# Order of hidden groups, form of the third layer and place of the decays in the layer 0 expert stage of a four-layer recurrent kernel

**Profile.** How to read it: one execution, slowest core, us unless ns; L and a number is a source line. 1 busy time by engine, 2 the same in 40 slices (tenths; PEclk the granted TensorE clock), 3 DMA queues, 4 the chain that set the end, 5 groups by cost and what they waited for, 6 DMA issues and landing times. The chain is left out here.

```text
span 2643.9 us, 30512 instructions
## 1 busy us (share of the span) xinstructions
PE 2168.4 (82%) x11396; PEld 1030.3 (39%) x11396; DVE 1635.4 (62%) x2357; ACT 1081.1 (41%) x1310; POOL 288.8 (11%) x395
## 2 busy tenths in 40 slices
PE   6287787757999997799797977576699999958997
PEld 3166666531333331344473432364123333233443
DVE  3544544438888883555465556976688888643333
ACT  2454554430666666222132221002246666813333
POOL 1422222320000000000000000600200000000000
PEclk7688888885999998799797987756689999967999
DMA  4333333113222211000000000000222222010000
GB/s 139 97 100 109 96 114 114 58 33 35 25 29 34 29 21 31 28 0 0 27 1 1 0 0 0 0 2 1 24 27 28 32 32 29 9 52 8 9 0 16
DMA packets 50611, 92.14 MB, mean 35 GB/s; under 512 B 18224, under 2 KB 28208, under 8 KB 46736
## 3 DMA queue, kind: packets, MB, share of 16 engines
q1 hardware_dynamic: 43648, 81.51, 14.4%
q0 software_dynamic: 2496, 5.13, 0.5%
q10 hardware_dynamic: 4320, 3.55, 0.4%
HBM read 60.52 MB, written 9.21 MB: 26 GB/s over the span
## 5 line engine op out<-in xcount | busy, mean ns | idle before, releaser
L1212 DVE TENSOR_REDUCE scratch<-psum 128x1 f32<-128x512 f32 x1024 | 683.1, 691 | 93.8 <-PE psum L1151 83.5
L1275 ACT ACTIVATE slots<-psum 128x1024 f32<-128x1024 f32 x512 | 524.2, 1024 | 338.8 <-PE psum L1163 334.0
L1151 PE MATMUL psum<-slots 96*128 96x512 bf16 x1024 | 426.4, 418 | 45.4 <-DMA slots<-experts 30.3
L1130 PE MATMUL psum<-slots 128*32 128x256 f32 x4096 | 325.9, 391 | 1.8 <-ACT slots L1275 1.7
L1163 PE MATMUL psum<-slots 99*128 99x512 bf16 x1024 | 309.1, 383 | 0.0
L1151 PEld LDWEIGHTS psum<-slots 96*128 96x128 bf16 x1024 | 99.1, 97 | 353.5 <-DVE scratch L1212 237.5
L791 PE MATMUL psum<-slots,experts 128*128 128x256 f32 x920 | 218.8, 395 | 0.0
L791 PEld LDWEIGHTS psum<-slots,experts 128*128 128x128 f32 x920 | 180.3, 201 | 31.9 <-issue 5.0
L1130 PEld LDWEIGHTS psum<-slots 128*32 128x32 f32 x4096 | 81.2, 108 | 218.8 <-issue 201.1
L1888 DVE TENSOR_TENSOR slots<-slots 128x2048 f32<-128x2048 f32 x32 | 73.4, 2292 | 150.1 <-ACT slots L1880 150.1
L863 ACT ACTIVATE slots<-psum,experts 128x256 f32<-128x256 f32 x184 | 82.5, 473 | 199.4 <-PE psum L791 199.0
(11 more groups left out here) (287 smaller groups left out, 2605.2 us busy)
## 6 DMA issues: line engine op xcount, KB each, us to landing
experts<-experts_in SPq DMA_DIRECT2D x23, 1026.0 KB, 5.1
slots<-experts SPq DMA_DIRECT2D x384, 48.0 KB
experts<-experts_in SPq DMA_DIRECT2D x23, 320.0 KB, 2.9
experts<-experts_in SPq DMA_DIRECT2D x23, 258.0 KB, 2.8
slots<-scratch SPq DMA_DIRECT2D x256, 1.5 KB
slots<-slots SPq DMA_DIRECT2D x128, 32.0 KB
experts<-experts_in SPq DMA_DIRECT2D x8, 512.0 KB, 4.7
experts<-experts_in SPq DMA_DIRECT2D x1, 3072.0 KB, 10.0
```

The lines of the kernel that those rows point to most:

```text
L1130: last = nc.tensor.matmul(kit.bank(6 + c)[32 * j:32 * j + 32, at:at + CH // 2], v[:, KT * b + t, h // 2 * 2:h // 2 * 2 + 2, :], probs[:, ( ...
L1151: nc.tensor.matmul(kit.bank(c), qs[0:PAIR_ROWS, r, t * P:(t + 1) * P], ks[0:PAIR_ROWS, r, c * CH:(c + 1) * CH], start=True, stop=True).the ...
L1212: nc.vector.tensor_reduce(half_max[:, i % 2, t, c:c + 1], kit.bank(c), AX.X, ALU.max, negate=True).then_inc(maxed, 1)
L1275: nc.scalar.activation(probs[:, u % RING, :], banks_b[u % 2], ACT.Exp, scale=scale).then_inc(exped, 1)
```

**Starting point.**

| what | before |
|---|---|
| median of 3 runs | 2651.59 us |
| lowest to highest | 2646.35 to 2654.5 us |
| the profiled execution | 2645.92 us |
| its span | 2643.9 us |
| TensorE busy | 2168.4 us (82%) |
| VectorE busy | 1635.4 us (62%) |
| ScalarE busy | 1081.1 us (41%) |
| GpSimd busy | 288.8 us (11%) |
| mean granted TensorE clock | 0.864 |

**Computes.**

```python
# scan: b, l, d = 2, 1024, 128 as tiled in the kernel; 16 states
dA = einsum('bld,dn->bldn', delta, A)
dB_u = einsum('bld,bld,bln->bldn', delta, u, B)
dA_cumsum = exp(...)                       # of dA summed from the right
xs = cumsum(dB_u * dA_cumsum, axis=1) / (dA_cumsum + 1e-12)
y = einsum('bldn,bln->bld', xs, C) + u * D
# experts: 8 of them, 2 per token, 128 -> 512 -> 512 -> 128
h = gelu(x @ W1 + b1, approximate=False)
h = gelu(h @ W2 + b2, approximate=False)
out = h @ W3 + b3
```

**Patch.** The first-layer groups of block i and the second-layer groups of block i-1 alternate, beginning with the second layer. Hidden groups have two banks in place of three; bank 2 takes the turned rows and the turned results. The third layer keeps W3 as the stationary operand and streams the 256 rows, so that its result has features on partitions; VectorE adds the bias (now one column) and copies it to SBUF, TensorE transposes it one iteration later, VectorE copies it out, and GpSimd's writes follow that copy. ScalarE computes the decays of the next iteration's steps. The ring of row blocks has seven places instead of five, and the first-layer weights and the rows are fetched at a later count of gelus.

```diff
-PIECES0 = (HID + HB, HB * HID + HB, HB * P + P)
+PIECES0 = (HID + HB, HB * HID + HB, HB * P + 1)
-X_RING = 5
+X_RING = 7
...
-    HIDDEN = 3
+    HIDDEN = 2
...
-                    sp.wait_ge(gelu_done, max(8 * i, 4))
+                    sp.wait_ge(gelu_done, 8 * i + 4)
                     fetch(0, i + 2)
                     fetch_rows(i + 2)
...
+            def turn_results(b):
+                pe.wait_ge(taken, b + 1)
+                if b + 4 >= n_blocks:
+                    pe.wait_ge(rows_ready, b)
+                for h in range(2):
+                    last = nc.tensor.transpose(kit.bank(2)[:, ROWS0 + h * P:ROWS0 + (h + 1) * P], y_block[b % 2][:, h * P:(h + 1) * P],
+                                               kit.c("ident"))
+                last.then_inc(y_turned, 1)
...
             def third(b):
-                pe.wait_ge(x_ready, min(b + 4, n_blocks))
                 if b >= 1:
                     pe.wait_ge(taken, b)
-                for h in range(2):
-                    for k in range(HB):
-                        last = nc.tensor.matmul(kit.bank(3)[:, h * P:(h + 1) * P], second_hidden[b % 2][:, k, h * P:(h + 1) * P],
-                                                w[:, k * P:(k + 1) * P], start=k == 0, stop=k == HB - 1)
+                for k in range(HB):
+                    last = nc.tensor.matmul(kit.bank(3)[:, 0:ROWS0], w[:, k * P:(k + 1) * P], second_hidden[b % 2][:, k],
+                                            start=k == 0, stop=k == HB - 1)
...
-            for i in range(n_blocks + 2):
+            for i in range(n_blocks + 3):
                 for k in scan_steps(i, 0):
                     spread_step(k)
-                if i < n_blocks:
-                    first(i)
                 for m in range(HB):
                     if 1 <= i <= n_blocks:
                         second(i - 1, m)
+                    if i < n_blocks:
+                        first(i, m)
                     if m == 1 and i + 1 < n_blocks:
                         turn_rows(i + 1)
+                    if m == 1 and i >= 3:
+                        turn_results(i - 3)
                 for k in scan_steps(i, 1):
                     spread_step(k)
-                if i >= 2:
+                if 2 <= i < n_blocks + 2:
                     third(i - 2)
...
             for i in range(n_blocks + 2):
-                steps = scan_steps(i, 0) + scan_steps(i, 1)
+                steps = scan_steps(i + 1, 0) + scan_steps(i + 1, 1)
                 if i == 0:
-                    decays(steps)
-                if i < n_blocks:
-                    w = ring[0][i % 2]
-                    for m in range(HB):
-                        gelu(first_hidden[i % 2][:, m], w[:, HID + m:HID + m + 1])
+                    decays(scan_steps(0, 0) + scan_steps(0, 1))
                 for m in range(HB):
                     if 1 <= i <= n_blocks:
                         w = ring[1][(i - 1) % 2]
                         gelu(second_hidden[(i - 1) % 2][:, m], w[:, HB * HID + m:HB * HID + m + 1])
-                    if m == 1 and i > 0 and steps:
+                    if i < n_blocks:
+                        w = ring[0][i % 2]
+                        gelu(first_hidden[i % 2][:, m], w[:, HID + m:HID + m + 1])
+                    if m == 1 and steps:
                         decays(steps)
```

More of the change, by code:

```diff
@@ L723, in experts_and_scan @@
     decay, share = rings[0:3], rings[3:6]
-    work, scan = halves(work_at, 2), halves(scan_at, 1)[0]
+    work, (scan, blocks_at) = halves(work_at, 2), halves(scan_at, 2)
     rows_in = [kit.slot(small_at)[:, r * 2 * TAGGED:(r + 1) * 2 * TAGGED].rearrange("p (h n) -> p h n", n=TAGGED) for r in range(X_RING)]
-    a = X_RING * 2 * TAGGED
-    x_block = [kit.slot(small_at)[:, a + r * ROWS0:a + (r + 1) * ROWS0] for r in range(2)]
+    x_block, y_block = ([blocks_at[:, (a + r) * ROWS0:(a + r + 1) * ROWS0] for r in range(2)] for a in (0, 2))
     rows_out = [kit.scratch[:, CH + r * ROWS0:CH + (r + 1) * ROWS0] for r in range(2)]
@@ L741, in experts_and_scan @@
         hidden, gelu_done, x_turned, x_ready, expert_out, taken = map(st.sem, ("hidden", "gelu", "x_turned", "x_ready", "expert_out", "taken"))
+        y_turned, rows_ready = st.sem("y_turned"), st.sem("rows_ready")
         b_spread, c_spread, decay_ready, share_ready = map(st.sem, ("b", "c", "decay", "share"))
@@ L797, in turn_rows, with first @@
                 pe.wait_ge(rows_landed[b % X_RING], 16 * (b // X_RING + 1))
-                if b >= 4:
-                    pe.wait_ge(taken, b - 3)
+                if b >= 5:
+                    pe.wait_ge(rows_ready, b - 4)
+                elif b >= 1:
+                    pe.wait_ge(x_ready, b)
                 for h in range(2):
-                    last = nc.tensor.transpose(kit.bank(3)[:, h * P:(h + 1) * P], rows_in[b % X_RING][:, h, 0:P], kit.c("ident"))
+                    last = nc.tensor.transpose(kit.bank(2)[:, h * P:(h + 1) * P], rows_in[b % X_RING][:, h, 0:P], kit.c("ident"))
                 last.then_inc(x_turned, 1)
-            def first(b):
+            def turn_results(b):
[6 more added lines that the diff above has]
+                last.then_inc(y_turned, 1)
+            def first(b, m):
                 w = ring[0][b % 2]
-                pe.wait_ge(landed[0][b % 2], 16 * (b // 2 + 1))
-                pe.wait_ge(x_ready, b + 1)
-                for m in range(HB):
-                    hidden_group([(w[:, m * P:(m + 1) * P], x_block[b % 2])])
+                if m == 0:
+                    pe.wait_ge(landed[0][b % 2], 16 * (b // 2 + 1))
+                    pe.wait_ge(x_ready, b + 1)
+                hidden_group([(w[:, m * P:(m + 1) * P], x_block[b % 2])])
             def second(b, m):
@@ L814, in second @@
                     pe.wait_ge(landed[1][b % 2], 16 * (b // 2 + 1))
-                    pe.wait_ge(gelu_done, 8 * b if b else 4)
+                    pe.wait_ge(gelu_done, 8 * b + 4)
                 hidden_group([(w[:, k * HID + m * P:k * HID + (m + 1) * P], first_hidden[b % 2][:, k]) for k in range(HB)])
@@ L916, in take_rows, with take_turned @@
                 dve.wait_ge(x_turned, b + 1)
-                nc.vector.tensor_copy(x_block[b % 2], kit.bank(3)[:, 0:ROWS0]).then_inc(x_ready, 1)
+                nc.vector.tensor_copy(x_block[b % 2], kit.bank(2)[:, 0:ROWS0]).then_inc(x_ready, 1)
             def take_result(b):
                 dve.wait_ge(expert_out, b + 1)
+                nc.vector.tensor_scalar(y_block[b % 2], kit.bank(3)[:, 0:ROWS0], ring[2][b % 2][:, HB * P:HB * P + 1], None,
+                                        ALU.add).then_inc(taken, 1)
+            def take_turned(b):
+                dve.wait_ge(y_turned, b + 1)
                 if b >= 2:
                     dve.wait_ge(arrivals.returned[b % 2], 32 * (b // 2))
-                bias = ring[2][b % 2][:, HB * P:HB * P + P].unsqueeze(1).broadcast_to([P, 2, P])
-                nc.vector.tensor_tensor(rows_out[b % 2].rearrange("p (h n) -> p h n", n=P),
-                                        kit.bank(3)[:, 0:ROWS0].rearrange("p (h n) -> p h n", n=P), bias, ALU.add).then_inc(taken, 1)
+                nc.vector.tensor_copy(rows_out[b % 2], kit.bank(2)[:, ROWS0:2 * ROWS0]).then_inc(rows_ready, 1)
             take_rows(0)
-            for i in range(n_blocks + 2):
+            for i in range(n_blocks + 3):
                 for k in scan_steps(i, 0):
                     scan_step(k)
+                if i >= 3 and i + 1 < n_blocks:
+                    dve.wait_ge(y_turned, i - 2)
                 if i + 1 < n_blocks:
                     take_rows(i + 1)
+                if i >= 3:
+                    take_turned(i - 3)
                 for k in scan_steps(i, 1):
                     scan_step(k)
-                if i >= 2:
+                if 2 <= i < n_blocks + 2:
                     take_result(i - 2)
@@ L947, in give_back @@
             def give_back(b):
-                pool.wait_ge(taken, b + 1)
+                pool.wait_ge(rows_ready, b + 1)
                 for h in range(2):
@@ L952, in give_back @@
                                                  rows_out[b % 2][:, h * P:(h + 1) * P], None).then_inc(arrivals.returned[b % 2], 16)
-            for i in range(n_blocks + 2):
+            for i in range(n_blocks + 3):
                 for k in scan_steps(i, 0) + scan_steps(i, 1):
                     add_step(k)
-                if i >= 2:
-                    give_back(i - 2)
+                if i >= 3:
+                    give_back(i - 3)
 def combine(kit, name, results_dram, top, scale, func, rows_at, dst):
@@ L2126, in expert_weights0 @@
         i["L0_ffn_W1"][e], tiles(column(i["L0_ffn_b1"][e])), tiles(i["L0_ffn_W2"][e]), tiles(column(i["L0_ffn_b2"][e])),
-        tiles(i["L0_ffn_W3"][e]), np.tile(i["L0_ffn_b3"][e], (128, 1))], 1) for e in range(8)])
+        tiles(i["L0_ffn_W3"][e]), column(i["L0_ffn_b3"][e])], 1) for e in range(8)])
 def empty_slots(top, n):
```

**Estimate beforehand.** TensorE was taken as the busiest engine, its idle time spent on VectorE. About 72 us removed against 79 to 90 us of bank waits and some 2 us gave +9 to +20 us: 2663 us, between 2632 and 2685.

**Outcome.** New time over old: 1.0249, so slower.

The changed kernel takes 2717.61 us (median of 4 runs, 2711.73 to 2718.6) against 2650.58 us before: a ratio of 1.0249, 95% interval 1.0227 to 1.0271, or 67 us slower. Its profiled execution took 2711.73 us, with a span of 2709.8 us and a mean granted TensorE clock of 0.855 (0.864 before). The forecast had the side right and the size wrong: 12 us.

What follows compares the result with a forecast made beforehand.

Steps and rivals of the forecast that it cites:

- the side: Whole kernel: slower at chance 0.50, within 0.3% at 0.22, faster at 0.28.
- the new waits: TensorE waiting for a bank during the decays: about 2.9 us 15 times, 5.1 us 7 times, 79 to 90 us.
- the hidden groups' own busy time: First- and second-layer groups in the changed stage: no change in busy time forecast, 0.
- the forecast +9 to +20 us: Sum for the changed stage: about 72 us removed against 79 to 90 us of waits and some 2 us added.
- this line's mean: Third layer before: 368 instructions, 69.2 us, taken to fall to 184 at 0.238 us, 44 us.
- forecast to save 25 us by its form: Third layer: from 69.2 us to 44 us with half the instructions; turning back adds 9 us, net 16 us.
- the 36.5 us before the third layer: TensorE's wait before the third layer: goes entirely with the decays ready and the copy in its own bank.
- the 58.4 us before the spreads of B and C: TensorE's wait before the spreads: half, 29 us, goes; the half from consecutive scan steps stays.
- the turns: Work for TensorE during the decays, with two groups some 3.0 us; if they overlap, the new waits make 90 us.
- the low end: Of the stage's sum of +9 to +20 us, the smaller slowdown was called likelier.
- The way in which the kernel was to end faster: Nearly all the 58.4 us before the spreads go, another 29 us: about 2635 us; chance of faster 0.28.

**Why the prediction was wrong.**

**The cause of the 67 us.** The hidden groups are the groups of matmuls of the first and second layer; ScalarE empties their banks with gelu. The alternating order with two banks leaves TensorE only one pair of them (2.32 us) to do while ScalarE is away computing the decays of the scan, for 4.89 or 7.06 us. TensorE then waits for a free bank, 22 times, and the idle time before the hidden groups rises from 0.0 to 92.8 us. While it waits, the clock granted to it falls to the lower level, and part of the work behind the wait runs at half speed: ten instructions took 3.27 to 4.26 us behind these waits, not 2.32. The hidden groups' busy time rose from 218.8 to 275.0 us with no arithmetic added. These two, +92.8 and +56.2 us, outweigh some 82 us saved elsewhere in the stage, and the kernel ends 67 us later. Filling the waits with matmuls of no use left the waits as long and brought the time from 2717.6 to 2670.6 us.

**The step that failed.** The prediction counted the new waits at their length only and left the hidden groups' own busy time as it was, without a reason. That term was thus zero and measured +56.2 us; added to the forecast +9 to +20 us it gives +65 to +76, around the measured +67. About 40 us of it went when the waits were filled (275.0 to 235.4 us): the ten instructions behind each of the 22 waits took 88.0 us together, and 53.4 us with the waits filled. The other 16 or so were not isolated one by one, but the trace shows where most of them lie. Fourteen uninterrupted runs of twenty instructions took 4.88 us each, against 4.48 us with three banks: some 6 us of short waits between pairs. And the seven runs of twenty behind a wait for a scan step took 49.6 us, where seven uninterrupted ones take 34.2: some 15 us of low clock, against some 8 us in the same place before (eight runs of 24 in 51.3 us, uninterrupted 5.38 us each).

**The clues were in the trace of before.** In that kernel the clock fell during a wait of 4.78 us, and the third layer behind it ran at 0.50 and took 3.75 us, where without a wait it took 1.95. The prediction used this line's mean as if it were the price of its form. The Trainium skill describes the pattern: "TensorE: Matmul & The Clock Gate", section "HAM oscillation — how this bites in real kernels", tells of a kernel in which every burst of matmuls started at the low clock because a wait for data stood before it. The trace of the changed kernel agrees, with a wait for PSUM banks in place of one for data: 0.61 and 0.56 behind waits of 3.35 and 5.52 us, and 1.00 when the waits were filled.

**Right for the wrong reason: the third layer.** It was forecast to save 25 us by its form (streaming 256 rows, half the instructions) and its row fell by 25.7 us. But with the decays computed one iteration ahead, and nothing else changed, the wait before the third layer went and the old form fell from 69.2 to 44.9 us; the new form takes 43.6 us at full clock. The gain was clock and not form. With the turning back, the new form took 2578.6 us against 2573.2 us for the old one (the intervals overlap), in the old order with three banks and the decays ahead.

**Right: the waits.** That the 36.5 us before the third layer would go, that about half of the 58.4 us before the spreads of B and C would stay (31.6), and that the new wait would be 79 to 90 us (92.8) was read from the lengths of the decays and of the groups, and held, the last at its upper end: the turns are done before ScalarE leaves (they start at 309.08 and 309.30 us, the table load at 309.78), so they fill nothing. The prediction thought the low end likelier. The way in which the kernel was to end faster, nearly all of the spreads' wait gone, did not come about.

**What was good in the change and what was bad.** The decays one iteration ahead, put alone into the kernel before, took 2573.2 us: a gain of 79 us. The rest of the change lost it and 67 us more. Times with the decays ahead, the streamed third layer, the longer ring and the later fetches, by order and banks:

| us | three banks | two banks |
|---|---|---|
| first layer's groups, then the second's | 2578.6 | 2602.9 |
| alternating groups | 2638.1 | 2717.6 |

(The two-bank kernels turn the results after the second pair, the three-bank ones after the third.) The order costs 60 us with three banks and 115 with two; two banks cost 24 us in the old order and 80 in the new. Neither alone makes the kernel slower than before, and with all the other parts the kernel takes 2578.6 us, 5 us from the decays ahead alone. Order and banks together decide how much work TensorE has queued while ScalarE is away, two large groups, the spread and the third layer in the old order, one large and one small group in the new.

**Busy time misled.** TensorE was busy for longer in the slower kernel, 2204.1 us against 2168.4, with fewer instructions. The Trainium skill, "Trainium Kernel Development and Optimization", section "Performance Expectations", calls matmul busy time a bad metric for how close a kernel is to its limit, because matmuls are pipelined. This trace agrees that it misleads, for another reason: here it is the clock.

**What to carry to other kernels.**

Price a wait of the matmul engine at its length plus what the work behind it takes at the lower clock: here 3.35 us of waiting cost another 1.6 us. That price is not fixed. Behind waits of 3.56 us for a scan step, in the same kernel, twenty instructions took up to 7.19 us instead of 4.88. In a variant that computes the decays after the last gelu of the iteration (2609.7 us), five of seven waits of 3.36 us cost nothing more than their length. What decides it was not tested. Before a line's mean is taken as the price of its form, look at the granted clock of its stretches; a slow line behind a wait is cured by taking the wait away. When a consumer engine goes away for a known time, count the work that its producer can do in the free buffers, and choose the order so that the large pieces lie there.

**What was not expected of the hardware.**

Adding 378 matmul instructions, 85.2 us of busy time, made the program 47 us faster; the hidden groups alone, at the higher clock, took 39.6 us less. And the length of a wait alone does not tell what follows: after waits of 1.2 to 1.4 us the hidden groups ran on at their usual pace (22 instructions in 5.05 us), after 3.35 us in the changed kernel they never did, and after 3.36 us in the variant just named they did five times in seven. The best version, the kernel before with the decays one iteration ahead and the spread of an iteration's second step moved earlier, took 2528 us; its hidden groups still wait 9.7 us for ScalarE, and nothing was tried against that.
